# A 2-stage transformer kernel on one core: gate projection with the operands swapped, state copy on VectorE, warm-up matmuls regrouped

## The chip, the cores and the metric

The kernel is one program on one of the eight cores of a Trainium2 chip. The metric is device time in microseconds (us) of that core. TensorE (PE; its weight loads are listed as PEld) does matmuls and transposes and writes PSUM; VectorE (DVE), ScalarE (ACT) and GpSimd (POOL) do the rest, and SyncE (SP) issues nearly all DMAs. The granted TensorE clock is given as a share of 2.4 GHz: 1.00 is 2.4 GHz, 0.50 is 1.2 GHz.

## The reference

Four sequences of 512 rows and 512 features pass through four blocks, each added back to x: an mLSTM with 16 heads of width 32 (layer norm first; keys and values are a context), a feed-forward block with spline-coded weights, an attention block, and a feed-forward block on quantised weights. The change touches the mLSTM alone. Per sequence b and head h it computes

```
ig = [q,k,v] @ Wi + bi ;  fg = [q,k,v] @ Wf + bf           # q = layernorm(x), k = v = context, 16 gates each
F  = cumsum(log_sigmoid(fg)) ;  z = ig - F ;  m = cummax(z)
D[s,t] = exp(z[t] - m[s])  for t <= s, else 0
C = (q_h k_h^T / sqrt(32)) * D ;  n = max(|sum_t C|, exp(-(F + m)))
h = (C / n) @ v_h ;  h = (h - mean h) / sqrt(var h + 1e-6) ;  x += tanh(g) * h * ln_scale
```

The cut by chunks of 128 rows is the kernel's own: within a chunk C is computed as it stands, and what earlier chunks contribute is a 32 x 33 matrix per head and chunk ("state") that the queries are multiplied with.

## The kernel before

`mlstm_phase` runs engine by engine, ordered by semaphores; each engine's list is written out by hand. It has three parts.

**Head** (until the gates are there). For each of the four sequences, DVE normalises x, PE transposes x and the context (`transposes`, L342: 8 tiles of 4 blocks), and ACT copies each tile to SBUF (L264). `gates(pair)` (L355) multiplies for two sequences: the stationary operand is the gate weight WG (128 x 32), the moving operand 512 rows of X or KT. The four sequences stand in the four quarters of the partitions of one PSUM bank. It is called after sequences 1 and 3. ACT adds the bias (L267), PE shifts the forget gates to the partitions of the input gates (L370), DVE masks unused rows (L529, L532), and then a chain of DVE and ACT operations with two scans gives z, m and F (L534 to L550), which PE transposes (L373, L378) for use per row.

**Loop** over 32 pairs of heads. PE: `scores(pair)` (L383) writes QK of two heads, `decay(n)` (L401) adds a mask and a broadcast row in bank E (two matmuls of 512 columns), `weigh(n)` (L414) multiplies CC with the values (4 matmuls with 33 moving columns), and once in two pairs, that is once a group of four heads, `read_state` (L446) and `state` (L426). ACT turns E into DD by exponentials (L318). DVE makes CC = QK * DD (L645), takes what read_state and weigh left in PSUM (`take_read` L608, `take_pair` L620), and then does work of other stages: spline coefficients in the first sequence, in the others two steps of the previous sequence's normalisation and a maximum over weights (L1167). `take_state(n)` (L298) is on ACT: four small activations that copy the diagonal blocks of the state, scaled, from PSUM bank T[0] to SS. `scores(pair+1)` waits for both CC of its predecessor; `weigh(n)` waits for CC of n, and CC of n waits for weigh(n-2).

`fill(n)` (L395) is one matmul of 512 columns into a bank that is about to be overwritten; its result is used nowhere. Nine stand in each group of four heads, singly, between the other PE work.

**Tail**: the last sequence is normalised and added to x. The other three blocks of the layer pair follow.

Of the kernel before, what the change touches and what calls it, by code (L numbers as in the profile page):

```python
# [18 lines left out]
P = 128  # L19
B, S, D = 4, 512, 512  # L20
NC = S // P
# [35 lines left out]
def shape_constants():  # L57

    ident = np.eye(P, dtype=np.float32)
    t, s = np.mgrid[0:P, 0:P]  # L60
    future = np.where(t > s, np.float32(-1e30), np.float32(0))
    k, h = np.mgrid[0:P, 0:NH]
    pick = ((k % 32 == h) & (k < 96)).astype(np.float32)
    p, c = np.mgrid[0:P, 0:HG * VW]
    own = np.where(p // DH == c // VW, np.float32(DH ** -0.5), np.float32(0))
    gate = (np.arange(P) % ROWS_G < NH)
    return np.concatenate([ident, future, pick, own, np.arange(P)[:, None], gate[:, None]], axis=1).astype(np.float32)


CST_W = P + P + NH + HG * VW + 2  # L70
# [9 lines left out]
def mlstm_phase(nc, A, X, tg, CST, idf, idb, spline, peaks, used, stack):  # L80
# [18 lines left out]
    WG = sb("WG", [P, 12, 32])  # L99
    TM = sb("TM", [P, 17, B, NH])  # L100
    NP = sb("NP", [96, B, S], BF16)
    ONE = sb("ONE", [P, S])
    ZALL = sb("ZALL", [P, S])
    BIAS = sb("BIAS", [P, 1])
# [53 lines left out]
    with nc.Block() as block:  # L158
        @block.sync
        def _(sp):  # L160
# [9 lines left out]
            for b in range(B):  # L170
                for q, name in enumerate(("L0_xattn_bi", "L0_xattn_bf")):
                    row = ROWS_G * b + NH * q
                    sp.dma_start(BIAS[row:row + NH, :], A[name].rearrange("(h a) -> h a", a=1)).then_inc(bias_loaded, 16)
# [22 lines left out]
        def _(pool):  # L196
            pool.memset(BIAS[:, :], 0.0).then_inc(pre_pool, 1)
            pool.memset(SS[:, :, :, :], 0.0).then_inc(pre_pool, 1)
# [53 lines left out]
        def _(act):  # L252
# [5 lines left out]
            act.wait_ge(pre_pool, 3)  # L258
# [6 lines left out]
            act.wait_ge(bias_loaded, 16 * 2 * B)  # L265
            act.wait_ge(gates_ready, 2)
            nc.scalar.activation(ZALL[:, :], O[0][:, :], ACT.Identity, bias=BIAS[:, 0:1]).then_inc(gates_taken, 1)  # L267
# [30 lines left out]
            def take_state(n):  # L298
                act.wait_ge(state_ready, n + 1)
                if n >= 2:  # L300
                    act.wait_ge(read_ready, n - 1)
                for j in range(HG):
                    rows, cols = slice(DH * j, DH * j + DH), slice(VW * j, VW * j + VW)
                    ins = nc.scalar.activation(
                        SS[rows, n % 2, :, cols], T[0][rows, 0:STATES].rearrange("p (c f) -> p c f", c=NC - 1)[:, :, cols],
                        ACT.Copy, scale=DH ** -0.5)
                ins.then_inc(state_taken, 1)

            act.wait_ge(tm_taken, 5)
            take_state(0)  # L310
            for b in range(B):
                for h in range(NH):
# [8 lines left out]
                    if n % HG == HG - 1 and n > HG and n // HG < HEADS // HG:  # L321
                        take_state(n // HG)
# [12 lines left out]
        def _(pe):  # L335
# [59 lines left out]
            def fill(n):  # L395
                if n < HEADS:
                    if n >= 2:
                        pe.wait_ge(d_ready, n - 1)
                    keep_warm(1, E[n % 2])

            def decay(n):  # L401
                if n >= HEADS:
                    return
# [22 lines left out]
            def state(n):  # L426
# [10 lines left out]
                for c in range(1, NC):  # L437
# [4 lines left out]
                    if c == 2 and n:  # L442
                        fill(HG * n + HG)
# [35 lines left out]
        def _(v):  # L479
# [16 lines left out]
            assert n_pre[0] == PRE_DVE  # L496
            n_own = [0]
# [5 lines left out]
            def owned():  # L503
                v.wait_ge(dve_own, n_own[0])

# [19 lines left out]
            gate_rows = CST[:, CST_W - 1:CST_W]  # L525
            v.wait_ge(t_ready, 8 * B)
            own(v.memset(ZF[96:P, :], 0.0))
            v.wait_ge(gates_taken, 1)
            own(v.tensor_scalar(ZI, ZALL[:, :], gate_rows, None, ALU.mult))  # L529
# [77 lines left out]

            def take_read(n):  # L608
# [1625 lines left out]
WARM_START = 12  # L2234

# [90 lines left out]
```

## Time and profile before

| | us |
|---|---|
| median of 3 runs | 1751.97 (1748.16 to 1753.56) |
| the profiled execution's own time | 1748.16 |
| its span | 1746.4 |
| PE busy | 1389.4 (80%) |
| DVE busy | 1243.4 (71%) |
| ACT busy | 767.4 (44%) |
| POOL busy | 321.9 (18%) |

The span runs from the first to the last instruction; 1.8 us of the execution's time lie around it. A busy PE in the table is a PE with matmuls in flight, at whichever clock was granted, so a slice that reads 9 can be work at half speed: the line PEclk has to be read beside it.

### The profile page before, as it was taken

The page shows a single profiled execution, that of the slowest core. Times are in us where ns is not written, and L with a number is a line of the kernel's source. Part 1 is how long each engine was busy: PE and PEld are TensorE (multiplying, and loading weights), DVE is VectorE, ACT ScalarE, POOL GpSimd, SP SyncE. Part 2 cuts the span into 40 slices and gives each one's busy share as a digit, 9 for nine tenths or more (in the row PEclk, how much of TensorE's full clock was granted, in tenths as well). Part 3 has the DMA queues.
Part 4 walks back from the last instruction along what each step waited for, and adds up shares of the span by engine and source line. Part 5 has one row for each costly group of instructions (what it writes and reads, how often), then busy time and mean ns, then how long its engine had stood idle before and what let it go on. Part 6 is the DMA issues. An engine that isn't in the chain of part 4 may idle for free. (4 is left out here: it accounts for less than half of the span.)

```text
span 1746.4 us, 24792 instructions
## 1 busy us (share of the span) xinstructions
PE 1389.4 (80%) x9060; PEld 788.7 (45%) x9060; DVE 1243.4 (71%) x1952; ACT 767.4 (44%) x1450; POOL 321.9 (18%) x233
## 2 busy tenths in 40 slices
PE   3589899735568798987487696877999999999997
PEld 2367677521233344433354464533444444444443
DVE  4354666676256777895799999858778877788764
ACT  2433444335334354432688797823333333333322
POOL 0021142244555455754000000000000000000000
PEclk9777888755789899999798798989999999999998
DMA  7012133214533324222503000000000000000000
GB/s 254 3 51 71 61 121 97 73 53 149 146 101 98 117 89 129 85 98 101 200 2 120 24 0 0 0 1 4 9 6 6 6 12 6 6 6 6 12 6 12
DMA packets 56494, 102.19 MB, mean 59 GB/s; under 512 B 9823, under 2 KB 20727, under 8 KB 56300
## 3 DMA queue, kind: packets, MB, share of 16 engines
q1 hardware_dynamic: 55148, 97.14, 17.1%
q0 software_dynamic: 1280, 4.20, 0.9%
q8 instruction: 38, 0.62, 0.1%
q14 instruction: 28, 0.23, 0.0%
HBM read 73.47 MB, written 27.66 MB: 58 GB/s over the span
## 5 line engine op out<-in xcount | busy, mean ns | idle before, releaser
L2047 PE MATMUL HG<-W1H,XT 128*128 128x512 f16 x512 | 166.7, 388 | 27.2 <-ACT XT L2008 20.7
L1521 PE MATMUL FD<-W0D,HH 128*128 128x512 f16 x512 | 159.2, 394 | 14.6 <-DMA W0D<-down_weights,IDX 11.0
L2047 PE MATMUL HU<-W1H,XT 128*128 128x512 f16 x512 | 163.2, 380 | 0.0
L2073 PE MATMUL HD<-W1H,HT 128*128 128x512 f16 x512 | 155.3, 380 | 0.0
L1515 PE MATMUL FG<-F,W0G 97*128 97x512 f16 x324 | 84.4, 394 | 49.8 <-DMA F<-features_kept 23.3
L318 ACT ACTIVATE DD<-E,TM 128x128 f32<-128x128 f32 x256 | 72.6, 370 | 115.8 <-PE E L411 115.6
L1768 ACT ACTIVATE PR<-A_S,NM,CM 128x512 f32<-128x512 f32 x128 | 99.5, 777 | 34.4 <-DVE NM L1909 34.4
L2016 ACT ACTIVATE SG<-HG,DS 128x512 f32<-128x512 f32 x64 | 43.9, 686 | 160.3 <-PE HU L2047 160.3
L2150 DVE SCALAR_TENSOR_TENSOR H<-HU,DS,SG 128x512 f32<-128x512 f32 x64 | 48.0, 750 | 87.4 <-ACT SG L2016 85.4
L1405 POOL TENSOR_TENSOR HL<-HM,HH 128x512 f16<-128x512 f32 x64 | 92.5, 1445 | 82.6 <-ACT HH L1444 82.0
L1521 PE MATMUL FD<-W0D,HL 128*128 128x512 f16 x256 | 100.8, 394 | 0.0
L2047 PE MATMUL HG<-W1L,XT 128*128 128x512 f16 x256 | 99.2, 388 | 0.0
L422 PE MATMUL O<-VA,CC 128*128 128x33 f32 x512 | 77.0, 301 | 26.5 <-DVE CC L645 26.5
L2073 PE MATMUL HD<-W1L,HT 128*128 128x512 f16 x256 | 97.3, 380 | 0.0
L2047 PE MATMUL HU<-W1L,XT 128*128 128x512 f16 x256 | 97.2, 380 | 0.0
L422 PEld LDWEIGHTS O<-VA,CC 128*128 128x128 f32 x512 | 79.3, 229 | 34.7 <-issue 30.2
L1907 DVE TENSOR_REDUCE NM<-A_S 128x1 f32<-128x512 f32 x128 | 86.3, 674 | 8.1 <-PE A_S L1795 8.1
L2047 PEld LDWEIGHTS HG<-W1H,XT 128*128 128x128 f16 x512 | 50.7, 99 | 91.2 <-DVE H L2150 27.7
L1913 DVE SCALAR_TENSOR_TENSOR PL<-A_P,PH 128x512 f16<-128x512 f32 x128 | 87.8, 686 | 5.4 <-ACT PH L1755 5.0
L1444 ACT CAST HH<-HM 128x512 f16<-128x512 f32 x64 | 39.5, 618 | 118.5 <-DVE HM L1608 118.5
L1795 PE MATMUL A_S<-KH,QH 128*128 128x512 f16 x128 | 51.8, 405 | 49.9 <-DVE VL L1902 49.9
L1803 PE MATMUL A_P<-CST,PR 128*128 128x128 f32 x512 | 83.4, 286 | 6.9 <-ACT PR L1768 6.3
(333 smaller groups left out, 3376.7 us busy)
## 6 DMA issues: line engine op xcount, KB each, us to landing
VALP<-in_ffn_weights_dram SPq DMA_DIRECT2D x24, 512.0 KB, 3.5
VALQ<-in_ffn_weights_dram SPq DMA_DIRECT2D x24, 512.0 KB, 3.6
quantised_weights<-QQ SPq DMA_DIRECT2D x24, 512.0 KB, 2.8
X<-in_x_dram SPq DMA_DIRECT2D x8, 1024.0 KB, 6.2
CTX<-in_ctx_dram SPq DMA_DIRECT2D x8, 1024.0 KB, 5.5
W1H<-quantised_weights SPq DMA_DIRECT2D x3, 2048.0 KB, 10.5
W1L<-quantised_weights SPq DMA_DIRECT2D x3, 2048.0 KB, 15.2
F<-features_kept SPq DMA_DIRECT2D x16, 288.0 KB
```

The costliest lines, as they stand in the source:

```text
L318: ins = nc.scalar.activation(DD[:, n % 4, c * P:(c + 1) * P], E[n % 2][:, c * P:(c + 1) * P], ACT.Exp, bias=TM[:, 13 + c, b, h:h + 1])
L422: last = pe.matmul(O[pair % 2][:, at:at + VW], CC[:, n % 2, c * P:(c + 1) * P], VA[:, b % 2, c, h, :], start=True, stop=True)
L1405: pool.tensor_tensor(HL[:, i, :], HM[:, i % 2, :], HH[:, i, :], ALU.subtract).then_inc(hl_ready, 1)
L1515: last = pe.matmul(banks[t][:, :], GW[rows, t, lhs, cols], F[b % 2][rows, rhs, c, :], start=(n == 0), stop=(n == 2))
L1521: last = pe.matmul(DN[c][:, :], lhs[:, i, c * P:(c + 1) * P], W2[:, i, part, :], start=(i == 0 and n == 0), stop=(i == KI - 1 and n == 2))
L1768: nc.scalar.activation(PR[:, u % 2, :], SB[u % 3][:, :], ACT.Exp, bias=NM[:, 1, u:u + 1], scale=CM[:, 5:6], accum_out=SM[:, u:u + 1]).then ...
L1795: last = pe.matmul(SB[u % 3][:, :], lhs[:, c, cols], rhs[:, c, par, :], start=(i == 0), stop=(i == 2))
L1803: last = pe.transpose(PB[u % 2][:, k * P:(k + 1) * P], PR[:, u % 2, k * P:(k + 1) * P], idf)
L1907: own.inc(v.tensor_reduce(NM[:, 0, u:u + 1], SB[u % 3][:, :], AX.X, ALU.max, negate=True))
L1913: v.scalar_tensor_tensor(out=PL[:, u % 3, :], in0=PB[u % 2][:, :], scalar=XS, in1=PH[:, u % 3, :], op0=ALU.mult, op1=ALU.subtract).then_in ...
L2047: ins = pe.matmul(bank[:, :], lhs, rhs, start=(i == 0), stop=(i == len(terms) - 1))
L2073: ins = pe.matmul(DN[0][:, :], HT[:, q, lp, k, :], W[:, 2, i * D:(i + 1) * D], start=(i == 0 and lp == 0 and W is WH), stop=(i == KI - 1 a ...
```

## The change

Four edits, all inside the mLSTM.

1. `gates(b)` works on one sequence, with the operands swapped: the stationary operand is a 128 x 128 block of X or KT, the moving one the gate weight with 32 columns. 32 matmuls a sequence give rows on partitions, in the bank O[b % 2]. DVE copies them to a new tile GS (`take_gates`), and PE transposes GS into the two banks T[0] and T[1], input and forget gates apart. ACT's bias step, PE's shift and DVE's masks go; DVE adds the biases while it reads the two banks.
2. `take_state(n)` moves from ACT to DVE, as one multiplication of 396 columns with a mask that holds the scale, placed ahead of the two CC of each even pair.
3. `fill` goes; `keep_warm(2, e)` stands ahead of the two matmuls of each `decay`.
4. Both decays of a pair now follow the pair's second `weigh`; before, one stood behind each `weigh`.

On PE, before, the head of the kernel between the context transposes of sequence 1 and the first transposes of sequence 2, and then from sequence 3 to the chain (O is the bank of the gates, WG the gate weight, X and KT the transposed rows):

```order
L352 MATMUL QK<-CST,KU 128x128 x8
L360 MATMUL O<-X,WG 32x512 x8
L360 MATMUL O<-KT,WG 32x512 x8
L352 MATMUL E<-CST,HN 128x128 x8
...
L352 MATMUL T<-CST,OUT 128x128 x8
L360 MATMUL O<-X,WG 32x512 x8
L360 MATMUL O<-KT,WG 32x512 x8
L370 MATMUL O<-ZALL,CST 112x512
```

The same places after the change; GS is the tile of copied gates:

```order
L332 MATMUL QK<-CST,KU 128x128 x8
L342 MATMUL O<-WG,X 128x32 x4
L342 MATMUL O<-WG,KT 128x32 x4
...
L332 MATMUL E<-CST,HN 128x128 x8
...
L342 MATMUL O<-WG,KT 128x32 x4
L356 MATMUL T<-CST,GS 128x128 x8
```

The pair of L342 rows repeats four times a sequence, once for each chunk of 128 rows, and one sequence's gates now stand after sequence 1, one after sequence 2 and two after sequence 3.

On PE in the loop, before, an odd pair of a group and the start of the next even pair (L422 weigh, L340 fill, L408 and L411 decay, L391 scores, L439 state):

```order
L422 MATMUL O<-VA,CC 128x33 x4
L340 MATMUL E<-FUT,IDB 128x512
L408 MATMUL E<-FUT,IDB 128x512
L411 MATMUL E<-NP,PICK 128x512
L391 MATMUL QK<-X,KT 128x128 x8
L340 MATMUL E<-FUT,IDB 128x512
L422 MATMUL O<-VA,CC 128x33 x4
L340 MATMUL E<-FUT,IDB 128x512
L408 MATMUL E<-FUT,IDB 128x512
L411 MATMUL E<-NP,PICK 128x512
L340 MATMUL E<-FUT,IDB 128x512
L439 MATMUL T<-VA,KU 128x132 x3
```

The odd pair after the change:

```order
L402 MATMUL O<-VA,CC 128x33 x4
L378 MATMUL QK<-X,KT 128x128 x8
L402 MATMUL O<-VA,CC 128x33 x4
L320 MATMUL E<-FUT,IDB 128x512 x2
L388 MATMUL E<-FUT,IDB 128x512
L391 MATMUL E<-NP,PICK 128x512
L320 MATMUL E<-FUT,IDB 128x512 x2
L388 MATMUL E<-FUT,IDB 128x512
L391 MATMUL E<-NP,PICK 128x512
L419 MATMUL T<-VA,KU 128x132 x6
L402 MATMUL O<-VA,CC 128x33 x4
```

All matmuls of 512 columns now stand in one stretch ahead of the state, and the next weigh follows the state directly, as before.

On DVE in the loop, before, from an odd pair's CC over the next even pair (L645 CC, L612 take_read, L628 take_pair, the rest work of other stages):

```order
L628 TENSOR_TENSOR OUT<-OUT,O 128x4x66
L590 TENSOR_REDUCE MU<-HN 128x32
L594 SCALAR_TENSOR_TENSOR HN<-MU,HN 128x1024
L1167 TENSOR_REDUCE AMQ<-VALP 128x32
L645 SCALAR_TENSOR_TENSOR CC<-QK,DD 128x512 x2
L612 TENSOR_TENSOR OUT<-T,TM 128x132 x3
L628 TENSOR_TENSOR OUT<-OUT,O 128x4x66
```

After the change, the same place:

```order
L618 TENSOR_TENSOR OUT<-OUT,O 128x4x66
L572 TENSOR_REDUCE MU<-HN 128x32
L576 SCALAR_TENSOR_TENSOR HN<-MU,HN 128x1024
L1159 TENSOR_REDUCE AMQ<-VALP 128x32
L594 TENSOR_TENSOR SS<-T,CST 128x396
L637 SCALAR_TENSOR_TENSOR CC<-QK,DD 128x512 x2
L602 TENSOR_TENSOR OUT<-T,TM 128x132 x3
```

The copy of the state now stands between an odd pair's other work and the two CC of the even pair; it waits for the last matmul of L419.

The diff, without the constants, the tile declarations and the bias loads:

```diff
-            def gates(pair):
-                pe.wait_ge(t_taken, 16 * pair + 16)
-                for k in range(2 * KD):
-                    for b in (2 * pair, 2 * pair + 1):
+            def gates(b):
+                pe.wait_ge(t_taken, 8 * b + 8)
+                if b >= 2:
+                    pe.wait_ge(gates_taken, b - 1)
+                for c in range(NC):
+                    for k in range(2 * KD):
                         src = QT(b) if k < KD else KT[:, b, :, :]
-                        last = pe.matmul(O[0][ROWS_G * b:ROWS_G * (b + 1), :], WG[:, k, :], src[:, k % KD, :],
+                        last = pe.matmul(O[b % 2][:, c * 32:(c + 1) * 32], src[:, k % KD, c * P:(c + 1) * P], WG[:, k, :],
                                          start=(k == 0), stop=(k == 2 * KD - 1))
...
-                if b % 2:
-                    gates(b // 2)
-            pe.wait_ge(gates_taken, 1)
-            pe.matmul(O[1][0:P - NH, :], idf[:, NH:P], ZALL[:, :], start=True, stop=True).then_inc(z_ready, 1)
+                if b:
+                    gates(b - 1)
+            gates(B - 1)
+            pe.wait_ge(gates_taken, B)
+            pe.wait_ge(t_taken, 8 * B)
+            for q in range(2):
+                for c in range(NC):
+                    last = pe.transpose(T[q][:, c * P:(c + 1) * P], GS[:, c, q, :, :].rearrange("p b r -> p (b r)"), idf)
+                last.then_inc(z_ready, 1)
...
-            def fill(n):
-                if n < HEADS:
-                    if n >= 2:
-                        pe.wait_ge(d_ready, n - 1)
-                    keep_warm(1, E[n % 2])
-
             def decay(n):
...
+                keep_warm(WARM_HEAD, e)
                 pe.matmul(e[:, :], idb, FUT[:, :, :], start=True, stop=False)
...
-                ahead = 2 * pair + 4
                 weigh(2 * pair)
-                fill(ahead)
-                decay(ahead)
                 if pair % 2 == 0:
                     read_state(pair // 2)
-                    fill(ahead + 1)
                 if pair + 1 < HEADS // 2:
                     scores(pair + 1)
-                    fill(ahead + 1)
                 weigh(2 * pair + 1)
-                fill(ahead + 1)
-                decay(ahead + 1)
+                for n in (2 * pair + 4, 2 * pair + 5):
+                    if n < HEADS:
+                        decay(n)
                 if pair % 2 == 1 and pair + 1 < HEADS // 2:
-                    fill(ahead + 2)
                     state(pair // 2 + 1)
...
-            nc.scalar.activation(ZALL[:, :], O[0][:, :], ACT.Identity, bias=BIAS[:, 0:1]).then_inc(gates_taken, 1)
...
-                for j in range(HG):
-                    rows, cols = slice(DH * j, DH * j + DH), slice(VW * j, VW * j + VW)
-                    ins = nc.scalar.activation(
-                        SS[rows, n % 2, :, cols], T[0][rows, 0:STATES].rearrange("p (c f) -> p c f", c=NC - 1)[:, :, cols],
-                        ACT.Copy, scale=DH ** -0.5)
-                ins.then_inc(state_taken, 1)
...
+            def take_gates(b):
+                v.wait_ge(gates_ready, b + 1)
+                if b == 0:
+                    v.wait_ge(pre_pool, 3)
+                v.tensor_copy(GS[:, :, :, b, 0:NH], O[b % 2][:, 0:NC * 2 * NH].rearrange(
+                    "p (c q h) -> p c q h", c=NC, q=2)).then_inc(gates_taken, 1)
...
+                if b >= 2:
+                    take_gates(b - 2)
+            take_gates(B - 2)
+            take_gates(B - 1)
+            v.wait_ge(bias_loaded, 16 * 2 * B)
             v.wait_ge(z_ready, 1)
-            owned()
-            own(v.tensor_scalar(ZF[0:P - NH, :], O[1][0:P - NH, :], gate_rows[0:P - NH, :], None, ALU.mult))
+            own(v.tensor_scalar(ZI, T[0][:, :], BIAS[:, 0:1], None, ALU.add))
+            v.wait_ge(z_ready, 2)
+            own(v.tensor_scalar(ZF, T[1][:, :], BIAS[:, 1:2], None, ALU.add))
...
+            def take_state(n):
+                v.wait_ge(state_ready, n + 1)
+                if n >= 2:
+                    v.wait_ge(read_ready, n - 1)
+                v.tensor_tensor(SS[:, n % 2, :, :], T[0][:, 0:STATES].rearrange("p (c f) -> p c f", c=NC - 1),
+                                own_mask.unsqueeze(1).to_broadcast([P, NC - 1, HG * VW]),
+                                ALU.mult).then_inc(state_taken, 1)
...
+                if pp % 2 == 0:
+                    take_state(pair // 2)
                 v.wait_ge(qk_ready, pair + 1)
```

## Rows read from the trace of the kernel before

**Rows 1.** The page: span, and PE and its clock in 40 slices.

```profile
span 1746.4 us, 24792 instructions
PE   3589899735568798987487696877999999999997
PEclk9777888755789899999798798989999999999998
```

**Rows 2.** Stages (start:end, length, busy by engine with counts, PEclk, DMA, GB/s).

```profile
25.30:68.90 43.60, 35.22 (x194) 21.13 (x194) 17.63 (x46) 19.23 (x37) 1.02 (x2) 0.96 0.33 123
91.30:345.40 254.10, 224.74 (x1562) 176.26 (x1561) 153.27 (x254) 103.09 (x335) 59.23 (x60) 0.81 0.24 77
345.40:1746.40 1401.00, 1121.31 (x7264) 585.14 (x7264) 1054.72 (x1611) 633.67 (x1060) 256.84 (x163) 0.90 0.16 51
```

**Rows 3.** Timeline of the head: start, length, engine, line, tiles [idle before, releaser].

```profile
39.05 3.63 PE L360 MATMUL O<-X,WG 128*32 128x512 f32 x16 [1.05 <-ACT KT L264]
46.04 1.09 PE L352 MATMUL E<-CST,HN 128*128 128x128 f32 x8
46.97 1.04 PE L352 MATMUL T<-CST,HN 128*128 128x128 f32 x8
...
54.15 1.92 PE L352 MATMUL QK<-CST,SQ 128*128 128x128 f32 x8
...
59.03 3.63 PE L360 MATMUL O<-X,WG 128*32 128x512 f32 x16 [0.83 <-ACT KT L264]
...
66.20 0.69 ACT L267 ACTIVATE ZALL<-O,BIAS 128x512 f32<-128x512 f32 x1 [7.22 <-PE O L360]
...
68.09 0.75 DVE L532 TENSOR_SCALAR VA<-O,CST 112x512 f32<-112x512 f32 x1 [0.69 <-PE O L370]
```

**Rows 4.** Timeline of PE: weigh at clock 1.00 and at 0.50.

```profile
95.72 0.97 PE L422 MATMUL O<-VA,CC 128*128 128x33 f32 x8
96.53 0.38 PE L340 MATMUL E<-FUT,IDB 128*128 128x512 bf16 x1
...
107.80 1.75 PE L422 MATMUL O<-VA,CC 128*128 128x33 f32 x8
```

**Rows 5.** The clock in stretches, columns as in rows 2.

```profile
31.40:39.00 7.60, 4.35 (x32) 3.57 (x32) 4.85 (x13) 5.02 (x12) 0.00 (x0) 1.00 1.01 362
140.40:142.90 2.50, 0.04 (x1) 0.00 (x0) 2.36 (x6) 1.14 (x4) 0.00 (x0) 0.83 0.00 0
142.90:155.50 12.60, 12.55 (x58) 10.05 (x58) 4.36 (x8) 2.75 (x10) 0.43 (x2) 0.50 0.20 32
```

**Rows 6.** Fifteen groups of four heads, from one read_state to the next.

```profile
156.70:168.00 11.30, 11.30 (x100) 9.13 (x99) 4.17 (x9) 5.54 (x20) 0.13 (x1) 1.00 0.19 57
...
180.30:199.00 18.70, 16.43 (x101) 12.57 (x100) 10.94 (x15) 5.77 (x21) 1.22 (x3) 0.73 0.21 72
...
sum 237.90, PE 213.45 PEld 167.18 DVE 144.59 ACT 97.96 POOL 48.53; mean PE 14.23 PEld 11.15 DVE 9.64 ACT 6.53 POOL 3.24
```

**Rows 7.** Timeline: an odd pair's end, the next even pair, a later weigh.

```profile
177.38 0.84 PE L439 MATMUL T<-VA,KU 128*128 128x132 f32 x6
...
177.96 1.27 DVE L645 SCALAR_TENSOR_TENSOR CC<-QK,DD 128x512 f32<-128x512 f32 x2
...
178.78 1.05 PE L422 MATMUL O<-VA,CC 128*128 128x33 f32 x8 [0.57 <-DVE CC L645]
...
181.20 0.70 DVE L612 TENSOR_TENSOR OUT<-T,TM 128x132 f32<-128x132 f32 x3 [1.97 <-PE T L452]
181.31 1.16 PE L391 MATMUL QK<-X,KT 32*128 32x128 f32 x16
...
185.69 1.28 DVE L645 SCALAR_TENSOR_TENSOR CC<-QK,DD 128x512 f32<-128x512 f32 x2
...
205.07 1.05 PE L422 MATMUL O<-VA,CC 128*128 128x33 f32 x8 [2.14 <-DVE CC L645]
```

**Rows 8.** A group of instructions in the loop: busy, mean ns | idle before.

```profile
L422 PE MATMUL O<-VA,CC 128*128 128x33 f32 x512 | 77.0, 301 | 26.5 <-DVE CC L645 26.5
```

More of the change, by code:

```diff
@@ L65, in shape_constants @@
     own = np.where(p // DH == c // VW, np.float32(DH ** -0.5), np.float32(0))
-    gate = (np.arange(P) % ROWS_G < NH)
-    return np.concatenate([ident, future, pick, own, np.arange(P)[:, None], gate[:, None]], axis=1).astype(np.float32)
-CST_W = P + P + NH + HG * VW + 2
+    return np.concatenate([ident, future, pick, own, np.arange(P)[:, None]], axis=1).astype(np.float32)
+CST_W = P + P + NH + HG * VW + 1
 PAIRS = NH // 2
@@ L99, in mlstm_phase @@
     WG = sb("WG", [P, 12, 32])
+    GS = sb("GS", [P, NC, 2, B, ROWS_G])
     TM = sb("TM", [P, 17, B, NH])
     NP = sb("NP", [96, B, S], BF16)
-    ONE = sb("ONE", [P, S])
-    ZALL = sb("ZALL", [P, S])
-    BIAS = sb("BIAS", [P, 1])
+    ONE = SS[:, :, :, :].rearrange("p a c f -> p (a c f)")[:, 0:S]
+    BIAS = sb("BIAS", [P, 2])
     FM = sb("FM", [P, NC])
@@ L171, in _ @@
                 for q, name in enumerate(("L0_xattn_bi", "L0_xattn_bf")):
-                    row = ROWS_G * b + NH * q
-                    sp.dma_start(BIAS[row:row + NH, :], A[name].rearrange("(h a) -> h a", a=1)).then_inc(bias_loaded, 16)
+                    sp.dma_start(BIAS[ROWS_G * b:ROWS_G * b + NH, q:q + 1], A[name].rearrange("(h a) -> h a", a=1)).then_inc(bias_loaded, 16)
             spline.load(sp)
@@ L197, in _ @@
             pool.memset(BIAS[:, :], 0.0).then_inc(pre_pool, 1)
-            pool.memset(SS[:, :, :, :], 0.0).then_inc(pre_pool, 1)
+            pool.memset(GS[:, :, :, :, :], 0.0).then_inc(pre_pool, 1)
             pool.memset(NP[:, :, :], 0.0).then_inc(pre_pool, 1)
@@ L257, in _ @@
             act.wait_ge(pre_dve, PRE_DVE)
-            act.wait_ge(pre_pool, 3)
             for b in range(B):
@@ L264, in _ @@
                     nc.scalar.copy(dst, ring[n % 6][:, :]).then_inc(t_taken, 1)
-            act.wait_ge(bias_loaded, 16 * 2 * B)
-            act.wait_ge(gates_ready, 2)
-            nc.scalar.activation(ZALL[:, :], O[0][:, :], ACT.Identity, bias=BIAS[:, 0:1]).then_inc(gates_taken, 1)
             act.wait_ge(az_ready, 1)
@@ L296, in spread @@
                 nc.scalar.activation(VR[:, :], VR[:, :], ACT.Sqrt, scale=1.0 / DH, bias=EPS[:, 2:3]).then_inc(sv_ready, 1)
-            def take_state(n):
-                act.wait_ge(state_ready, n + 1)
-                if n >= 2:
-                    act.wait_ge(read_ready, n - 1)
-                for j in range(HG):
-                    rows, cols = slice(DH * j, DH * j + DH), slice(VW * j, VW * j + VW)
-                    ins = nc.scalar.activation(
-                        SS[rows, n % 2, :, cols], T[0][rows, 0:STATES].rearrange("p (c f) -> p c f", c=NC - 1)[:, :, cols],
-                        ACT.Copy, scale=DH ** -0.5)
-                ins.then_inc(state_taken, 1)
             act.wait_ge(tm_taken, 5)
-            take_state(0)
             for b in range(B):
@@ L320, in _ @@
                     ins.then_inc(d_ready, 1)
-                    if n % HG == HG - 1 and n > HG and n // HG < HEADS // HG:
-                        take_state(n // HG)
                     if b == 1 and h == SQUARE_HEADS[0]:
@@ L393, in scores @@
                 last.then_inc(qk_ready, 1)
-            def fill(n):
-                if n < HEADS:
-                    if n >= 2:
-                        pe.wait_ge(d_ready, n - 1)
-                    keep_warm(1, E[n % 2])
             def decay(n):
-                if n >= HEADS:
-                    return
                 b, h = divmod(n, NH)
@@ L441, in state @@
                         i += 1
-                    if c == 2 and n:
-                        fill(HG * n + HG)
                 last.then_inc(state_ready, 1)
@@ L496, in _ @@
             assert n_pre[0] == PRE_DVE
+            own_mask = CST[:, 2 * P + NH:CST_W - 1]
             n_own = [0]
@@ L524, in _ @@
                                     ALU.subtract, ALU.mult).then_inc(xn_ready, 1)
[L525 to L529, printed above, removed]
+                if b >= 2:
[3 more added lines that the diff above has]
+            v.wait_ge(bias_loaded, 16 * 2 * B)
             v.wait_ge(z_ready, 1)
-            owned()
-            own(v.tensor_scalar(ZF[0:P - NH, :], O[1][0:P - NH, :], gate_rows[0:P - NH, :], None, ALU.mult))
+            own(v.tensor_scalar(ZI, T[0][:, :], BIAS[:, 0:1], None, ALU.add))
+            v.wait_ge(z_ready, 2)
+            own(v.tensor_scalar(ZF, T[1][:, :], BIAS[:, 1:2], None, ALU.add))
             owned()
@@ L2234 @@
 WARM_START = 12
+WARM_HEAD = 2
 def build_program(nc, A, out):
```

## The prediction

> **What bounds the kernel now.** I read the page first. PE is in flight in 80% of the 1746.4 us, and its clock line shows that many slices are worked at less than full speed [rows 1]. So I split the span into stages. All four edits lie in 25 to 345 us; the 1401 us behind them do the same work before and after, and I count them as unchanged, shifted [rows 2]. In the head, up to the forget gates, PE is in flight for 35.2 of 43.6 us, and the timeline shows a chain through it: gates of sequences 0 and 1 (39.05 to 45.9), transposes of sequence 2, of sequence 3, gates of 2 and 3 (59.03 to 66.1), ACT, shift, DVE until 68.84 [rows 3]. After that the chain of DVE and ACT operations, which nothing of the change makes longer, is carried along. In the loop PE works 224.7 of 254.1 us at a mean clock of 0.81 [rows 2]. Fifteen groups of four heads take 237.9 us. Six run at clock 1.00, 11.3 to 12.6 us each with a mean of 12.0, and PE has no idle in the first of them. Nine take 16.3 to 20.6 us, mean 18.5 [rows 6]. In each of those nine PE waited for CC at least as long as the 2.14 us at 205.07 [rows 7], while DVE was busy with work of other stages; 26.5 us of such waits stand at L422 in all [rows 8]. Behind such a wait the clock goes to 0.50 (1.2 GHz) and stays there although PE is then in flight without a pause: 12.6 us at 0.50 after 2.5 us without work [rows 5]. Waits of 0.57 us [rows 7] and a thin 7.6 us with 4.35 busy [rows 5] were followed by no fall. So the loop is bound by PE, and a wait of PE costs itself and then half speed: 18.5 - 11.3 - 2.5 = 4.7 us for a fall.
>
> **Gates.** Before: 2 x 7.2 us, of which each matmul record covers 512 columns, side by side in quarters of the array [rows 3]. After: 32 matmuls a sequence, which the profile writes as 64 records (f32 matmuls show as two), each with its own 128 x 128 f32 weights and 32 moving columns. The nearest row is weigh: same weights, 33 columns, 8 records. The next matmul starts 0.81 us after its first, and its last ends after 0.97, so a record is 0.10 to 0.12; I take 0.112 us at 1.00, and 1.75 us / 8 = 0.22 at 0.50 [rows 4]. A sequence then costs 64 x 0.112 = 7.2 us at 1.00 and 14.0 at 0.50, and four cost 28.8 or 56 where 14.4 stood.
>
> The Trainium skill, "TensorEngine Tiling (Array Packing)", Instruction Overhead, puts a small matmul at about 60 cycles, whatever its moving columns. By that a record is an estimated 25 ns and a sequence 1.6 us, far under the row of weigh. Under "When to Use Tiling" the same page recommends for a moving side of 32 columns what the kernel before does: swap the operands and use column tiles.
>
> None of it is covered: PE is the chain. Transposes of sequences 2 and 3 must wait for gates(0) and gates(1), and take 3.5 us each at 1.00 (4 tiles, each 0.93 or less from start to start), 7.0 at 0.50 [rows 3]. DVE's statistics of sequence 3 now wait behind take_gates(0), but are done within gates(1), so they hide. gates(0) starts at 37.9, as it no longer waits 1.05 for the last copy. Low bound, all at 1.00: 37.9 + 28.8 + 7.0 = 73.7; take_gates 0.5, 16 transposing records 1.8, DVE's bias 0.9: 76.9, against 68.84: +8. High bound, all at 0.50: 37.9 + 56 + 14 + 0.5 + 3.6 + 0.9 = 112.9: +44. No row shows seven microseconds of nothing but such matmuls. What speaks for a fall: in the 12.6 us at 0.50 weigh and scores did not bring the clock back, and at 46 to 59 the dense transposes ran at 0.50 for only part of the time (1.92 us for a tile at 54.15, 1.09 at 46.04) [rows 3, 5]. So I expect the clock to go down in each block of gates and to come back in the transposes, and take the middle, +27.
>
> **Removed with it.** ACT's bias step, PE's shift and DVE's masks are replaced by the terms above. The state copies that leave ACT bring nothing: ACT is busy for 103 of the loop's 254 us and is not on its path [rows 2]. POOL's larger memset is over before take_gates.
>
> **State copy on DVE.** Before, the two CC of the even pair ran while PE did the state (177.96, state from 177.38), so weigh waited 0.57 [rows 7]. Now DVE waits for the end of the state, copies 396 columns from PSUM, and only then makes CC; weigh is queued directly behind the state on PE, and with it read_state, scores and both decays. Duration of the copy: between 0.23 for 132 columns (L612, a third of 0.70) and 0.64 for 512 (L645, half of 1.27) [rows 7]; by columns 0.52, and with the start of a lone instruction 0.56. PE's wait: 0.2 + 0.56 + 0.8 (from CC's start to weigh's, 177.96 to 178.78) = 1.55 us in every group.
>
> **Decays regrouped.** In an even pair with full DVE work, DVE needs from weigh's start: read_state ended and seen 1.9, then 181.20 to 185.69 = 4.5, then 0.8 to weigh: 7.2 to 7.4 [rows 7]. PE has 5.4: from 178.78 to 181.31 are 2.53, less four matmuls of 512 columns (0.22 each at 2.4 GHz) 1.66 for weigh and read_state; scores 1.1, weigh 0.93, eight matmuls of 512 columns 1.74. So a second wait of 1.95 us; before it was 2.1 or more, with no first one. The decays themselves are early enough: four DD are ahead.
>
> **Fills.** Eight a group for nine: -0.22. They stand in one stretch instead of between the waits; no wait is made shorter by them. In the first four decays they add 0.4 before the first CC.
>
> **Loop sum.** At 1.00 throughout: PE's work is 11.3 - 0.2 = 11.1; nine groups at 11.1 + 1.55 + 1.95 = 14.6, six at 12.65: 207.5, against 237.9: -30. With a fall in all 15 at 4.7: +40. I take nine falls, as before, since the second wait sits in the same groups and the first is shorter than any that was followed by a fall: -30 + 42 = +12. The first wait of the last group and the first decays: +2.
>
> **Sum.** 1748.2 (the profiled execution) + 27 + 12 + 2 = 1789. The runs shown have their median 3.8 above that execution; for a median of new runs I say 1792.
>
> **Rivals.**
> - *The grouped matmuls keep the clock up.* If 3.4 us of 512-column matmuls in one piece, and waits of 1.55 and 1.95 for one of 2.1 or more, leave the clock at 1.00 in loop and gates, the loop gives 30 and the gates cost 8: 1748 - 30 + 8 + 2 = 1728, faster. It decides from four falls or fewer (4 x 4.7 = 19 of the 20 us). For it: 7.6 thin microseconds without a fall [rows 5]. Against: falls came behind 2.14 us, and two waits in a group are five microseconds apart. 7%.
> - *Every wait brings the clock down.* Falls in all 15 groups, gates at 0.50 nearly throughout: 27 becomes 40, 12 becomes 40: 1830. For it: after a fall weigh, scores, weigh are seven microseconds without a 512-column matmul. The Trainium skill, "TensorE: Matmul & The Clock Gate", A second HAM failure mode, describes short idle times of PE between groups of matmuls that swing the clock; by that rule this rival holds, and the trace agrees only for waits from 2.1 us. 18%.
> - *Weight loads hide.* A gate record costs its moving columns alone: 0.227 us x 32/512 = 14 ns, 3.6 us for four sequences instead of 14.4; -11 + 12 + 2: 1751, no change. Against it stands each row of weigh. 3%.
>
> My forecast has 72%. Its own range is 1772 to 1812. Eight in ten: 1764 to 1830, from gates at +14 and a loop at 0 up to most of the second rival. About 0.3% (5 us) is what a measurement of this kernel can tell from no change. Faster 0.07, same 0.04, slower 0.89.
>
> **What would show it.** The gate rows (L342) of a sequence at 7 us or more, with the clock line at 0.50 for part of 40 to 90 us; the forget gates (L514) ready near 96; PE waiting 1.5 us at L402 for DVE once a group, right after L419, and DVE's L594 before it; a second wait near 2 us in even pairs of the same groups as before; loop plus 12; everything behind it 1401 us. I am wrong if the clock stays at 1.00 through the gates, if the loop's mean clock rises above 0.9, or if L594 runs while PE has other work.

## The result, and the profile after

The changed kernel takes 1802.81 us (median of 4 runs, 1799.13 to 1804.16) where the kernel before takes 1752.03 in runs beside it: ratio 1.029, 95% interval 1.0267 to 1.0312. It is slower by 51 us. The forecast was 1792 and its range 1764 to 1830, so the time lies inside it, above the middle. The profiled execution took 1801.04.

The page of the changed kernel, the rows that answer to [rows 1] and [rows 8] (busy us, mean ns | idle before, releaser):

```profile
span 1799.2 us, 25134 instructions
...
PE   3968988955368689898486966967999999999997
...
PEclk9669877875588899999788988989999999999998
...
L402 PE MATMUL O<-VA,CC 128*128 128x33 f32 x512 | 81.7, 310 | 41.3 <-DVE CC L637 41.3
```

PE is in flight for nine tenths of the second slice now, at a clock of 0.6, and it waits 41.3 us for CC where it waited 26.5. To see where the 52.8 us between the two spans come from, the span is cut at the same events in both: the forget gates ready (end of L514; before, L532), the first weigh, the last weigh, the end. Before, these stand at 68.84, 95.7, 344.1 and 1746.4; after, at 93.8, 121.9, 390.8 and 1799.2. The stages of the changed kernel, as in [rows 2] (the sums of busy time, then PEclk, DMA share, GB/s):

```profile
25.20:93.90 68.70, 65.41 (x392) 63.24 (x392) 18.49 (x49) 19.09 (x36) 1.02 (x2) 0.72 0.21 77
...
121.90:390.80 268.90, 227.56 (x1525) 174.06 (x1523) 156.09 (x264) 82.53 (x261) 53.72 (x54) 0.82 0.23 73
```

The loop of the kernel before, between the same two events:

```profile
95.70:344.10 248.40, 221.54 (x1538) 174.56 (x1536) 150.88 (x250) 99.46 (x322) 55.33 (x56) 0.81 0.25 79
```

Head +25.0, the chain to the first weigh +1.2, first to last weigh 248.4 to 268.9 = +20.5, behind it 1402.3 to 1408.4 = +6.1; together 52.8.

**The gates.** Timeline of PE in the head (start, length, line, tiles), to be held against [rows 3]:

```profile
39.73 0.98 PE L342 MATMUL O<-WG,X 128*128 128x32 f32 x8
40.54 1.06 PE L342 MATMUL O<-WG,KT 128*128 128x32 f32 x8
41.43 1.06 PE L342 MATMUL O<-WG,X 128*128 128x32 f32 x8
...
46.98 1.89 PE L342 MATMUL O<-WG,KT 128*128 128x32 f32 x8
48.69 1.95 PE L332 MATMUL E<-CST,HN 128*128 128x128 f32 x8
...
52.73 1.04 PE L332 MATMUL E<-CST,OUT 128*128 128x128 f32 x8
53.60 0.98 PE L342 MATMUL O<-WG,X 128*128 128x32 f32 x8
...
67.47 0.98 PE L342 MATMUL O<-WG,X 128*128 128x32 f32 x8
...
88.78 1.89 PE L342 MATMUL O<-WG,KT 128*128 128x32 f32 x8
91.06 1.97 PE L356 MATMUL T<-CST,GS 128*128 128x128 f32 x8 [0.38 <-DVE GS L484]
```

Eight records start 0.89 us after their predecessors (40.54, 41.43) and later 1.71 (46.98, 48.69): 0.111 us a record at clock 1.00, 0.213 at 0.50. No row in the block has an idle time, and the clock falls all the same, in each of the three blocks. Behind the first two it comes back in the transposes (1.95 us for a tile at 48.69, 1.04 at 51.86); behind the third it doesn't (1.97 us at 91.06).

**The loop.** Three of the fifteen groups of four heads, and the sum over all (as in [rows 6]):

```profile
174.50:187.50 13.00, 11.65 (x100) 9.34 (x100) 4.54 (x10) 4.34 (x16) 0.00 (x0) 1.00 0.31 93
...
220.00:239.00 19.00, 13.53 (x101) 9.81 (x100) 11.69 (x17) 8.31 (x20) 0.00 (x0) 0.91 0.14 38
...
273.10:294.10 21.00, 19.65 (x100) 14.62 (x100) 11.32 (x16) 5.51 (x17) 1.76 (x3) 0.59 0.16 51
...
sum 258.80, PE 217.72 PEld 164.90 DVE 150.01 ACT 81.73 POOL 47.64; mean PE 14.51 PEld 10.99 DVE 10.00 ACT 5.45 POOL 3.18
```

258.8 stand where 237.9 stood. The first of the three is a group with the clock up and one wait; the second has the clock up nearly throughout and is long by its waits, 5.5 us without a matmul in flight; the third is long by its clock.

In the fifteen groups PE is without a matmul for 258.8 - 217.7 = 41.1 us, against 237.9 - 213.5 = 24.5 before. The time at half clock, added up over the groups from their PEclk, is 88 us against 89 before, and half of it is what it costs. What is left, PE's work at full clock, is 217.7 - 44 = 173.9 us, 11.6 a group, against 169.0, 11.3 a group. So the 20.9 us that the groups lost are 16.6 of waits and 4.9 of work, and the clock cost half a microsecond less than before. Why the same work takes longer is not shown; one place where it does is weigh, whose eight records take 0.81 us with a fill ahead and behind (159.00 to 159.81 in the kernel before) and 0.91 right behind scores (262.00 to 262.91 here).

Two places of the timeline show where the waits come from. First, the wait behind the state, and what the clock does behind it:

```profile
184.31 0.95 PE L419 MATMUL T<-VA,KU 128*128 128x132 f32 x7
186.62 1.05 PE L402 MATMUL O<-VA,CC 128*128 128x33 f32 x8 [1.35 <-DVE CC L637]
187.50 1.13 PE L430 MATMUL T<-SS,X 128*128 128x132 f32 x6
188.56 2.08 PE L378 MATMUL QK<-X,KT 32*128 32x128 f32 x16
190.57 1.92 PE L402 MATMUL O<-VA,CC 128*128 128x33 f32 x8
```

scores (L378) take 2.08 us here and 1.16 at clock 1.00: the half clock came behind a wait of 1.35 us, with none longer ahead of it in its group. Second, the end of the group 220.00 to 239.00:

```profile
231.10 1.14 ACT L300 ACTIVATE DD<-E,TM 128x128 f32<-128x128 f32 x4 [4.10 <-PE E L391]
...
232.26 1.28 ACT L290 ACT_TABLE_LOAD   x1
...
233.56 0.35 ACT L290 ACTIVATE VR<-VR,EPS 128x64 f32<-128x64 f32 x1
233.92 1.28 ACT L300 ACT_TABLE_LOAD   x1
233.94 0.55 DVE L584 RECIPROCAL VR<-VR 128x64 f32<-128x64 f32 x1 [5.90 <-ACT VR L290]
234.53 1.23 DVE L587 TENSOR_TENSOR HN<-HN,VR 128x1024 f32<-128x1024 f32 x1
...
235.67 1.21 DVE L1159 TENSOR_REDUCE AMQ<-VALP 128x32 f32<-128x1024 f32 x1
236.80 0.56 DVE L594 TENSOR_TENSOR SS<-T,CST 128x396 f32<-128x396 f32 x1
237.28 1.28 DVE L637 SCALAR_TENSOR_TENSOR CC<-QK,DD 128x512 f32<-128x512 f32 x2
...
238.10 1.05 PE L402 MATMUL O<-VA,CC 128*128 128x33 f32 x8 [4.07 <-DVE CC L637]
```

Read it from the bottom: PE waits 4.07 us for CC; CC and the state copy (L594) stand on DVE behind two operations of the previous sequence's normalisation and the maximum over weights (L1159); the first of these, a reciprocal, waits 5.90 us for ACT's square root (L290); ACT takes the square root only behind the exponentials of head 14 of the sequence (`SPREAD_HEAD`, a constant of the kernel), and these wait for that head's decay (L391), which now comes behind the odd pair's second weigh. That is sequence 1; in sequences 2 and 3 the same place has 4.81 us each.

### The profile page after: what moved, and what is told of

Same layout as the page of the kernel before. It is cut to its first block and busy times, and to the rows that moved or that the text cites. A ratio compares the mean times of both kernels' runs of the same rounds, so it can differ in the third digit from the quotient of the medians.

```text
span 1799.2 us, 25134 instructions
## 1 busy us (share of the span) xinstructions
PE 1431.3 (80%) x9253; PEld 832.6 (46%) x9253; DVE 1250.0 (69%) x1971; ACT 750.3 (42%) x1385; POOL 321.8 (18%) x233
## 5 line engine op out<-in xcount | busy, mean ns | idle before, releaser
L1513 PE MATMUL FD<-W0D,HH 128*128 128x512 f16 x512 | 160.8, 397 | 12.9 <-DMA W0D<-down_weights,IDX 10.3
L402 PE MATMUL O<-VA,CC 128*128 128x33 f32 x512 | 81.7, 310 | 41.3 <-DVE CC L637 41.3
L1513 PE MATMUL FD<-W0D,HL 128*128 128x512 f16 x256 | 101.2, 395 | 0.0
```

The lines of the kernel that those rows point to most:

```text
L402: last = pe.matmul(O[pair % 2][:, at:at + VW], CC[:, n % 2, c * P:(c + 1) * P], VA[:, b % 2, c, h, :], start=True, stop=True)
L1513: last = pe.matmul(DN[c][:, :], lhs[:, i, c * P:(c + 1) * P], W2[:, i, part, :], start=(i == 0 and n == 0), stop=(i == KI - 1 and n == 2))
```

## The experiments

Times are medians, with the kernel before in runs beside it. Stage lengths (gates ready; first to last weigh; the rest) are those of each profiled execution. Time at half clock in the loop is worked out from a window's row as 2 x (1 - PEclk) x length: 2 x 0.19 x 248.4 = 94 us before, 2 x 0.18 x 268.9 = 97 after. The 95% intervals of the ratios reach 3 to 13 us to either side, so a few microseconds between two of these kernels mean nothing.

### One part at a time

The gates alone, on the loop of before:

```diff
 # the changed kernel, with take_state on ACT, fill(n) and the decays as before
+            take_state(0)            # on ACT
+                fill(ahead)
+                decay(ahead)
```

> The kernel before with the new gates alone (state copy on ACT, fills and decays as before). Theory A (head and loop add up): the forget gates are ready 25 us later (93.8 against 68.8), the loop stays at 248 +- 6 us, so about 1752 + 25 + a few = 1779 to 1785. Rival B (the loop's loss comes from the phase in which it starts, not from its own edits): the loop takes some 20 us more here too, 1798 or more.

1771.48 (1766.3 to 1781.4), ratio 1.0103 (1.0042 to 1.0164). The gates are ready at 95.6, the loop takes 248.4, to a tenth what it took before, the rest 1406.2. The loop came out as expected, the median below the expectation: the profiled execution, at 1779.2, is among the slower ones of this kernel. So the gates cost 27 us in that execution and 19.5 in the median, of which the interval allows 7 to 29.

The state copy on DVE alone, on the kernel before:

```diff
-                    if n % HG == HG - 1 and n > HG and n // HG < HEADS // HG:
-                        take_state(n // HG)          # on ACT, four activations
...
+                if pp % 2 == 0:
+                    take_state(pair // 2)            # on DVE, one multiplication
```

> The kernel before with the state copy on DVE alone, ahead of the even pair's two CC. Theory A: PE waits 1.35 us at weigh directly behind each of 16 states where it waited 0 to 0.6; 15 to 22 us more idle, in part in place of older idle; the loop gets 10 to 25 us longer: 1762 to 1777. Rival B: in most groups PE works at 0.50 or waits in the even pair anyway, and the wait is absorbed: 1750 to 1756.

1788.78, ratio 1.0221 (1.0159 to 1.0283): 12 us above the upper end of what my theory gave. The loop takes 282.8, longer than in the whole change:

```profile
97.70:380.50 282.80, 243.86 (x1538) 189.00 (x1536) 157.13 (x265) 84.89 (x262) 54.54 (x55) 0.76 0.21 69
```

2 x 0.24 x 282.8 = 136 us at half clock, 42 more than before, which cost 21; the waits of PE longer than 0.3 us add up to 38.7 against 26.9, another 12. 33 of the 34.4 us are in these two. About a third of the copy's price is waits and two thirds are the clock, which fell 15 times in this loop and 10 times in the one before. Falls alone are a poor count: with the gates alone there are 12, in a loop of the same length.

The regrouped decays and fills alone, on the kernel before:

```diff
-                fill(ahead + 1)
-                decay(ahead + 1)
...
+                for n in (2 * pair + 4, 2 * pair + 5):
+                    if n < HEADS:
+                        decay(n)             # keep_warm(2, e) stands in decay
```

> The kernel before with fills and decays in the new order alone. Theory A: the even pair's wait stays near 2 us in the same groups, and in the third group of a batch the exponential of head 14, and behind it ACT's square root, comes later, so DVE waits 5 to 6 us for it instead of 2.7; net 0 to +8 us: 1752 to 1760. Rival B: one stretch of 512-column matmuls brings the clock back sooner and wins: 1735 to 1748.

1763.03, ratio 1.007 (1.0045 to 1.0096): slower by 11, 3 above my range. The loop takes 255.8 (+7.4), with waits of 2.93, 3.71 and 3.21 us of PE where the square root stands in sequences 1 to 3; in the kernel before weigh waits less than 0.3 us at each of these places.

Both edits of the loop, with the gates of before:

```diff
 # the kernel before, with take_state on DVE and the regrouped decays
```

> The kernel before with the state copy on DVE and the new order of fills and decays, old gates. Theory A: the loop takes 265 to 270 us as in the changed kernel, against 282.8 with the state copy alone: the two loop edits do not add (34 + 7), since the fills in one piece bring the clock back sooner. Total 1752 + 20 + 5 = 1772 to 1782. Rival B: they add up to 40 us, and the changed kernel's loop was lucky in its phase: 1790 or more.

1771.59 (10 runs), ratio 1.0105 (1.0067 to 1.0142): +18.6. The two edits of the loop don't add up: +36.8 and +11.0 alone, +18.6 together. Its one profiled execution took 1791.6, 20 us above the median, so no trace shows why they don't add up. Gates +19.5 and loop +18.6 make 38 of the 51 us. The intervals of the two (7 to 29 and 12 to 25) leave room for all 51, so the last 13 need no cause of their own, and these runs show none.

### What the gates' matmuls cost

The changed kernel, with the same 32 columns read four times over, so that each matmul moves 128 columns (three quarters of what it writes are copies that nothing reads):

```diff
-                        last = pe.matmul(O[b % 2][:, c * 32:(c + 1) * 32], src[:, k % KD, c * P:(c + 1) * P], WG[:, k, :],
+                        last = pe.matmul(O[b % 2][:, c * P:(c + 1) * P], src[:, k % KD, c * P:(c + 1) * P],
+                                         WG[:, k, :].unsqueeze(1).to_broadcast([P, 4, 32]),
```

> The changed kernel with the gate weight read four times over, so that each gate matmul moves 128 columns instead of 32 (three quarters of the result are unused copies). Theory A: a record is bound by its weight load, so it takes the same 0.112 us at 1.00, and the clock fell because few columns moved; now it stays at 1.00 through the gates, the forget gates are ready near 78 instead of 93.8, total 1783 to 1790. Rival B: the clock falls in the gates for another reason, or the wider matmul costs more: 1800 to 1815.

1778.71, ratio 1.0189 (1.0116 to 1.0262): 24 us faster than the changed kernel, 4 us better than my range. Timeline of PE, the stage, and DVE's last step to the forget gates, here and in the changed kernel:

```profile
37.29 1.06 PE L342 MATMUL O<-WG,X 128*128 128x128 f32 x8
38.19 1.06 PE L342 MATMUL O<-WG,KT 128*128 128x128 f32 x8
...
71.97 1.06 PE L342 MATMUL O<-WG,KT 128*128 128x128 f32 x8
```

```profile
25.20:75.70 50.50, 46.64 (x392) 44.83 (x391) 18.14 (x48) 18.17 (x36) 1.02 (x2) 1.00 0.29 105
```

```profile
74.85 0.74 DVE L515 TENSOR_SCALAR VA<-T,BIAS 128x512 f32<-128x512 f32 x1
```

```profile
93.07 0.75 DVE L514 TENSOR_SCALAR VA<-T,BIAS 128x512 f32<-128x512 f32 x1
```

Eight records are 0.90 us apart (0.89 with 32 columns) with four times the columns, so neither 32 nor 128 columns set the time of a record; PEld is in flight in 44.8 of PE's 46.6 us here, and in 63.2 of 65.4 in the changed kernel. What differs is the clock, 1.00 from end to end against 0.72. The gates are ready at 75.6 instead of 93.8. 2.4 of these 18.2 us lie ahead of the first gate matmul (37.29 here, 39.73 there), where the two kernels are the same. From that matmul to the forget gates it is 38.3 us here, 54.1 in the changed kernel and 29.8 in the kernel before. So of the 25 us that the head lost, 15.8 are the half clock, 8.5 the matmuls themselves, and 0.7 the later start.

### What the state copy costs in the whole

The changed kernel, with the state copy back on ACT (the edit is the reverse of the one above):

> The changed kernel with the state copy back on ACT; new gates, new order of fills and decays. Theory A (the edits add in the order seen so far): head +25, loop as with the decays alone (255.8 us), so about 1752 + 25 + 8 + 5 = 1785 to 1792, 11 to 18 less than the changed kernel. Rival B (the 1.35 us waits are covered once fills stand in one piece): no difference from 1803.

1784.85, ratio 1.0163 (1.011 to 1.0216), as expected. The loop takes 254.5 for 268.9. 19 us of the 51 hang on the copy's engine, and 31.8 are left, which is what the gates (+19.5) and the decays (+11.0) cost alone.

### The square root

The changed kernel, with ACT's square root one head earlier:

```diff
-SPREAD_HEAD = 14
+SPREAD_HEAD = 13
```

> The changed kernel with ACT's square root of the normalisation (and its two table loads) issued behind the exponentials of head 13 instead of head 14. Theory A: the waits of 4 to 5 us at weigh in the third group of a batch come from this square root queued behind the exponential of head 14, which now waits for a later decay; they shrink to about 1.4 us, in all 8 to 12 us and perhaps a fall of the clock less: 1785 to 1796. Rival B: DVE is late there by its own work: 1800 to 1806.

1777.51, ratio 1.0131 (1.0068 to 1.0194): 25 us faster than the changed kernel, more than I had for it. How long DVE's reciprocal waited for VR, first in the kernel before, then after, then in this one (us, times; the fourth time stands behind the loop):

```profile
  DVE VR L602: 9.9, 4
```

```profile
  DVE VR L584: 16.3, 4
```

```profile
  DVE VR L584: 2.5, 4
```

```profile
120.10:365.80 245.70, 212.29 (x1510) 163.91 (x1523) 156.37 (x264) 82.45 (x261) 51.88 (x51) 0.87 0.25 79
```

The last line is the loop's window in the kernel with 13. The waits of 4.07 to 4.81 us are gone; PE's waits fall from 41.1 to 31.3 us, and the time at half clock from 97 to 2 x 0.13 x 245.7 = 64, which is worth another 16. Together 26, for 23.2 of the loop. One line is worth half of what the change lost. The line alone was not tried on the kernel before. DVE waits 2.65 us for the square root there in sequence 1, but no wait of PE follows from it; on top of the fills of the next section the line took another 9.7 us off that kernel.

### Does more work of PE help?

The kernel before, with eight more fills (matmuls whose result nothing reads) where PE waits longest, at the end of the even pair in nine groups:

```diff
                 decay(ahead + 1)
+                if pair % PAIRS in (2, 4) or pair == 0:
+                    for _ in range(8):
+                        fill(ahead + 2)
```

> The kernel before with eight more fills (1.75 us at 1.00) at the end of each even pair in which PE then waits 2.1 to 3.2 us for CC. Theory A (half or more of the loop's loss is the clock that falls behind such a wait, not the wait): the waits shrink to 0.4 to 1.5 us, falls in the loop go from 10 to 4 or fewer, time at 0.50 from 93 us to under 40, the loop from 248 to 205 to 225 us, total 1710 to 1730. Rival B (the clock falls anyway, and more PE work only delays): 1752 to 1770.

1731.33, ratio 0.9838 (0.9782 to 0.9894): faster than the kernel before by 22 us (19 to 38 by the interval), 1 above my range. Its loop:

```profile
96.10:324.10 228.00, 211.22 (x1582) 163.57 (x1608) 151.89 (x250) 99.55 (x321) 55.44 (x56) 0.91 0.26 86
```

It takes 228.0 for 248.4, 3 more than I had; time at half clock 2 x 0.09 x 228 = 41 for 94. Half of the difference, 26 us, is what the clock gives back, 72 fills of 0.22 us take 16 of it, and PE's waits fall from 26.9 to 14.2 us, as the fills now stand in them. Together that is 23, for 20.4 of the loop.

The changed kernel, with five fills behind each state:

```diff
+                if pair and pair % 2 == 0 and 2 * pair + 4 < HEADS:
+                    pe.wait_ge(d_ready, 2 * pair + 3)
+                    keep_warm(5, E[0])
                 weigh(2 * pair)
```

> The changed kernel with five more fills (1.1 us at 1.00) between each state and the weigh behind it, where PE waits 1.35 us for the state copy and CC on DVE. Theory A (these short waits, together with the thin work around them, bring the clock down in some groups): the waits shrink to 0.3 to 0.5 us, falls in the loop from 12 to 6 to 9, the loop from 269 to 248 to 260 us; total 1782 to 1795. Rival B (a wait of 1.35 us never brings the clock down): falls as before, total 1800 to 1806.

1795.54, ratio 1.0236 (1.0199 to 1.0273): 7 us faster than the changed kernel, which the intervals of the two hardly tell from none, and at the very end of my range; the loop takes 262.1, 2 above it. The falls went from 12 to 11 and not to the 6 to 9 that I expected. The waits behind the state were covered, and the clock fell at the waits further on, of 1.4 to 4.8 us.

The kernel before, with those eight fills and the square root one head earlier:

```diff
+                    for _ in range(8):
+                        fill(ahead + 2)
...
-SPREAD_HEAD = 14
+SPREAD_HEAD = 13
```

> The kernel before with the eight fills in its longest waits and, besides, ACT's square root behind head 13 instead of 14. Theory A: the three falls that were left each followed a wait of 1.9 to 2.3 us that this square root caused; none or one is left, time at 0.50 in the loop falls from 41 to under 15 us, the loop from 228 to 208 to 216: total 1708 to 1720. Rival B: the waits move to another place: 1726 to 1735.

1721.66 (1715.4 to 1726.1), ratio 0.9825 (0.9787 to 0.9863): the fastest of all, 31 us under the kernel before, 2 above my range. The loop and weigh's row in it, against 77.0 us busy and 26.5 idle in [rows 8]:

```profile
94.70:309.90 215.20, 202.39 (x1582) 156.65 (x1608) 148.95 (x250) 99.32 (x321) 55.37 (x56) 0.95 0.28 91
```

```profile
L422 PE MATMUL O<-VA,CC 128*128 128x33 f32 x512 | 67.4, 278 | 10.7 <-DVE CC L648 9.5 <-issue 0.6 <-ACT DD L318 0.3
```

The changed kernel, with 128 columns in the gates, five fills and the earlier square root:

> The changed kernel with gate matmuls of 128 columns, the square root behind head 13, and five fills behind each state. Theory A (the three findings are independent): forget gates near 76 instead of 94, waits of 4 to 5 us gone, fewer falls: 1803 - 18 - 20 - 5 to 15 = 1750 to 1762, level with the kernel before. Rival B (they overlap): 1765 to 1778.

1758.24 (10 runs), ratio 1.0035 (1.0016 to 1.0055). 45 of the 51 us are taken back without undoing one of the four edits. That doesn't make the edits free: the fills and the earlier square root take the kernel before to 1721.66, 37 us below this one. From the first gate matmul to the forget gates it is 38.3 us here too.

### Six microseconds behind the loop

The kernel before, with 24 memsets on DVE between the mLSTM and what follows, which only delay:

```diff
             v.wait_ge(x_final, B)
+            for _ in range(24):
+                own(v.memset(SQ[:, :, :], 0.0))
+                owned()
```

> The kernel before with 24 clearing operations of DVE (about 2 us each, some 47 us) at the end of the mLSTM, after its last use of the tile. Nothing else changes, so this measures what a later start alone does to the three blocks behind. Theory A (the blocks behind the loop take 1402 to 1408 us, by how they lie to the changes of the clock and to the DMAs): total 1752 + 47 plus 0 to 6. Rival B (the 6 us that the changed kernel lost behind the loop come from its own edits): 1752 + 47 + at most 1.

1803.22, ratio 1.0282 (1.0236 to 1.0327). The memsets took 24 x 2.26 = 54.2 us, more than the 47 that I meant. In the profiled execution what lies behind the last weigh grew by 57.9, 3.7 more than the delay; in the medians the whole kernel grew by 50.1 (41 to 57), so they show no loss beyond the delay. The loop, which is the same code, took 244.9 us in this execution and 248.4 in the other, so 3.7 us is what two executions can differ by. The down projection of the first feed-forward block (first and last start) shows that block, before (L1521), after (L1513), with the delay (L1524), and in the fastest kernel, with the eight fills and the earlier square root (L1524 too):

```profile
L1521 PE MATMUL FD<-W0D,HH x512: 376/380/635, 494.7 to 821.2; 128*128 128x512 f16 x171
```

```profile
L1513 PE MATMUL FD<-W0D,HH x512: 377/379/635, 542.7 to 873.8; 128*128 128x512 f16 x171
```

```profile
L1524 PE MATMUL FD<-W0D,HH x512: 377/379/634, 545.8 to 874.7; 128*128 128x512 f16 x171
```

```profile
L1524 PE MATMUL FD<-W0D,HH x512: 377/379/634, 462.0 to 792.2; 128*128 128x512 f16 x171
```

From first to last start it is 326.5, 331.1, 328.9 and 330.2 us for the same matmuls. 4.6 of the 6.1 us are lost in there after the change; the clock (0.92 before, 0.91 after over this block) and PE's waits for the features that a DMA brings (23.3 us before, 26.0 after) are the two places that I can name. A later start does not explain it: the last of the four starts 33 us earlier than the kernel before and still takes 3.7 longer. In the kernels here the part behind the last weigh, of which none changes a line, runs from 1402.3 to 1408.5 us, not in the order of its start: the kernel before has 1402.3 with its loop ended at 344.1, the one with the state copy back on ACT 1403.0 at 376.9, and the fastest 1408.0 at 309.9. So the 6.1 us may be no more than the spread between executions, with the one profiled execution of the kernel before at its lower end. The cause is open.

## Why the prediction was right and wrong

**Gates: the mechanism right, the size in part luck.** +25.0 where 27 stood, ready at 93.8 where 96 stood. The record taken from weigh, 0.112 and 0.22 us, measured 0.111 and 0.213, and the clock fell in each block of gates and came back in the transposes behind the first two, as put down. The bound with everything at 1.00, 76.9 - 37.9 = 39.0 us from the first gate matmul on, came out with 128 columns as 38.3. But 27 was the middle between +8 and +44, and no row said how long the clock would stay down. The Trainium skill, "TensorEngine Tiling (Array Packing)", Instruction Overhead, has about 60 cycles a matmul; by that the estimate was 25 ns a record. The trace doesn't agree: 111 ns, with 32 columns and with 128 (there 112). The rival in which weight loads hide falls with it.

**State copy: the wait right, the rule on the clock wrong.** The wait is 1.35 to 1.42 us in twelve of the fifteen groups where 1.55 stood; the copy takes 0.57 us (mean of 15) where 0.56 stood. What failed is the reason given for nine falls, "the first is shorter than any that was followed by a fall". At 186.62 the clock falls behind a single wait of 1.35 us, and the same happens at 202.8, 272.2 and 329.0. In this the second rival, every wait brings the clock down, had more in it than 18% said, but groups such as 174.50 to 187.50 kept 1.00 through the same wait. In the sum the error cost next to nothing, and that is luck: the loop has 12 falls where it had 10, several of them short, and the time at half clock is nearly the same, 97 us for 94. With the copy alone it is 136. The runs don't settle which waits are followed by a fall.

**Decays regrouped: a wait was missed.** The second wait came at 1.4 to 2.1 us (1.95 stood), in seven even pairs and not nine. What I didn't see is ACT. I wrote that the decays are early enough, as four DD are ahead; that is right for DVE's CC and wrong for the square root, which ACT does only behind the exponentials of head 14. In the kernel before, DVE waited 9.9 us for it already, and a decay that moves behind the second weigh pushes it on. Three waits of 4.07, 4.81 and 4.81 us of PE are the result, where the decays alone gave 2.93, 3.71 and 3.21.

**Loop sum: +14 predicted, 1.2 + 20.5 = +21.7 measured.** For the fifteen groups the sum comes to some 250 us and the trace to 258.8. Its parts are waits of 15 x 1.55 + 9 x 1.95 = 40.8, PE's work at 15 x 11.1 = 166.5 and nine falls at 4.7 = 42.3, which is 249.6 (nine groups of 14.6 and six of 12.65 are 207.3, where it has 207.5). The waits measured 41.1, but made of other pieces: the three long ones that were missed make up for second waits that were fewer and shorter, which is luck again. The half clock cost 44. The term that was mis-sized is PE's work at full clock: 173.9 us, 11.6 a group for 11.1, and a light group takes 13.0 for 12.65. The 11.1 was taken from the group in which PE never waited.

**Behind the loop: not settled.** "Unchanged, shifted" was 6.1 us short in the profiled executions, which is half of the miss between them (52.8 for 41). Unchanged parts vary by as much from one kernel's execution to the next, so no run shows that the change caused it.

**The rival of grouped matmuls** had it that long stretches of 512 columns keep the clock up. Beside the copy there is something in it: the regrouped decays take back 18 of the 37 us that the copy costs alone, and the time at half clock is 97 us in the changed loop and 136 with the copy alone. With the copy on ACT they only cost.

## What to carry to other kernels

Before an instruction is moved, follow its product through every engine that takes it, and look at what stands in the queue behind each taker: here one square root behind an exponential behind a decay. A wait on a PE that does small f32 work is priced with the clock behind it. Cheap repairs are work that nobody needs, put where PE waits (22 us in one kernel, 7 in the other), or one constant that takes the wait away (25 us). Swapping the operands so that the 128 x 128 side became the weights and 32 columns were moved was a loss here: a record took the same time with 32 columns as with 128, with weight loads in flight nearly throughout.

## What the hardware showed that I had not expected

- f32 matmuls with fresh 128 x 128 weights start 0.11 us apart with 32 moving columns and with 128, and at 32 columns the clock went to 1.2 GHz in a stretch without an idle time, which at 128 columns, same pace, it did not.
- Adding 72 matmuls of 0.22 us made the kernel 22 us faster.
- The two table loads around ACT's square root take 1.28 us each, and the operation starts 0.02 us behind the first (232.26 + 1.28 to 233.56). The Trainium skill, "ScalarE: Activation LUTs", What ACT_TABLE_LOAD costs, has 1283 ns for the load, and the trace agrees; of the 1380 ns for draining that it adds, these rows show nothing.
- The same feed-forward block took 326.5, 328.9, 330.2 and 331.1 us in four kernels that don't touch it.
